# Attention maxima by pairs of PSUM banks, and the exponentials' ring cut from three banks to two

**Profiler page.** The page is one execution under the profiler, slowest core; times in us unless marked ns, Lnnn a source line. Parts: engine busy times, 40 slices in busy tenths (PEclk is TensorE's granted clock), DMA queues, the critical chain, the costliest instruction groups (busy, mean ns, idle before and its releaser), DMA issues.

```text
span 1014.2 us, 20738 instructions
## 1 busy us (share of the span) xinstructions
PE 845.1 (83%) x5138; PEld 557.5 (55%) x5139; DVE 662.5 (65%) x1886; ACT 568.6 (56%) x1262; POOL 435.4 (43%) x526
## 2 busy tenths in 40 slices
PE   4459999952388999999999999999974599999980
PEld 2139999951244545555555555455431298888870
DVE  6765555531486878877887888878657754444447
ACT  2466666630045766767676676767743765555540
POOL 4287777437610513306051422000111877777770
PEclk9659999985689999999999999999987599999995
DMA  9102222212312221212222131211021011111118
GB/s 330 40 16 68 65 64 65 63 45 69 85 43 66 56 79 49 84 48 74 65 62 80 46 87 47 66 45 45 2 56 28 11 53 49 52 52 52 50 52 249
DMA packets 55198, 67.31 MB, mean 66 GB/s; under 512 B 8416, under 2 KB 43488, under 8 KB 53040
## 3 DMA queue, kind: packets, MB, share of 16 engines
q1 hardware_dynamic: 46288, 48.60, 16.2%
q0 software_dynamic: 8864, 18.17, 6.3%
HBM read 41.71 MB, written 23.99 MB: 65 GB/s over the span
## 4 chain that ended last, share of the span: by engine, by line
PE 55%; POOL 14%; DMA 10%; issue 7%; DVE 6%; ACT 4%; SPq 3%; DVEq 0%; POOLq 0%; ACTq 0%
PE psum L902 11%; PE psum L911 10%; PE psum L922 10%; PE psum L834 8%; PE psum L845 7%; POOL y_rows L539 6%; POOL xs L531 6%; DMA qx<-qx 4%; DMA qx<-max_parts 3%; ACT tile_row L758 2%; DVE neg_max L1234 2%; PE psum L797 2%; PE psum L858 2%; DMA qk_rows<-k_parts 1%; ACT tile_row L756 1%
## 5 line engine op out<-in xcount | busy, mean ns | idle before, releaser
L1234 DVE TENSOR_REDUCE neg_max<-psum 128x1 f32<-128x512 f32 x512 | 326.3, 684 | 75.1 <-PE psum L902 74.9
L706 ACT ACTIVATE xn<-psum 128x512 f32<-128x512 f32 x512 | 278.2, 597 | 140.0 <-PE psum L911 138.6
L902 PE MATMUL psum<-kx,qx 128*128 128x512 f32 x512 | 233.5, 463 | 15.2 <-DMA qx<-qx 11.2
L911 PE MATMUL psum<-qx,kx 128*128 128x512 f32 x512 | 204.6, 405 | 2.2 <-ACT xn L706 1.2
L902 PEld LDWEIGHTS psum<-kx,qx 128*128 128x128 f32 x512 | 99.4, 195 | 148.5 <-DVE neg_max L1234 115.4
L531 POOL DMA_INDIRECT xs<-xn_rows,token x142 | 136.3, 960 | 71.1 <-PE psum L825 40.7
L834 PE MATMUL psum<-xsT,w_up 128*128 128x128 f32 x1136 | 158.9, 284 | 3.5 <-issue 0.2
L845 PE MATMUL psum<-w_all,hT 128*128 x1136 | 158.0, 282 | 0.1
L834 PEld LDWEIGHTS psum<-xsT,w_up 128*128 128x128 f32 x1136 | 141.1, 195 | 14.0 <-issue 9.0
L1177 DVE TENSOR_SCALAR hT<-psum,w_up 128x128 f32<-128x128 f32 x284 | 86.6, 347 | 93.8 <-PE psum L834 93.1
L673 ACT ACTIVATE hT<-psum,w_up 128x128 f32<-128x128 f32 x284 | 88.8, 363 | 105.0 <-PE psum L834 104.5
(11 more groups left out here) (133 smaller groups left out, 695.8 us busy)
## 6 DMA issues: line engine op xcount, KB each, us to landing
qx<-qk_rows SPq DMA_DIRECT2D x64, 128.0 KB
kx<-qk_rows SPq DMA_DIRECT2D x64, 128.0 KB
w_all<-in_experts SPq DMA_DIRECT2D x8, 578.0 KB, 8.5
y_slots<-ys SPq DMA_DIRECT2D x71, 64.0 KB, 1.5
xn_rows<-xn SPq DMA_DIRECT2D x16, 256.0 KB, 3.4
qk_rows<-q_parts SPq DMA_DIRECT2D x8, 512.0 KB, 2.8
qk_rows<-k_parts SPq DMA_DIRECT2D x8, 512.0 KB, 2.8
xn<-y_rows SPq DMA_DIRECT2D x16, 256.0 KB, 4.7
```

The source lines that it names most:

```text
L706: nc.scalar.activation(probs[:, c % 2, j, :], ps_st[place], ACT.Exp, scale=HD ** -0.5).then_inc(exp_sb, 1)
L902: nc.tensor.matmul(bank, qx[:, g, j, c * P:(c + 1) * P], kx[:, g, j, :], start=True, stop=True).then_inc(s_ps, 1)
L911: nc.tensor.matmul(ps_st[place], kx[:, g, j, c * P:(c + 1) * P], qx[:, g, j, :], start=True, stop=True).then_inc(st_ps, 1)
L1234: nc.vector.tensor_reduce(neg_max[:, g % 2, j, c:c + 1], bank, AX.X, ALU.max, negate=True).then_inc(s_max, 1)
```

**Starting point.**

| what | value |
|---|---|
| time, median of three runs | 1019.96 us (1019.65 to 1020.43) |
| the profiled execution: its time, its span | 1015.9 us, 1014.2 us |
| busy from 480 to 580 us (attention): PE, DVE, ACT | 98.26, 82.57, 68.54 us of 100 |
| granted TensorE clock there | 1.00 |
| one maximum (L1234), x512 | mean 684 ns; three in a row 1.88 us |
| one exponential (L706), x512 | mean 597 ns |
| steady distance of two starts of S and T matmuls (606.63, 606.86, 607.10 us) | 0.23 to 0.24 us |
| V (L922): distance to the start before and to the one after it (607.32, 607.65, 608.64 us) | 0.33 us, 0.99 us |
| the S after V: distance to the next start (608.64, 608.98 us) | 0.34 us |
| score loads that wait for DVE (L902, PEld), 400 to 780 us | 112 times, 82.1 us |
| DMA `qx<-qx` in the chain at 430.27 us | 8.13 us |
| V starts before and behind it in the chain | 420.50 and 440.50 us, five chunks apart |

**Reference program.**

```python
x = x + 0.5 * ffn(layernorm(x))
h = layernorm(x)
q, k, v = proj(Wq, bq), proj(Wk, bk), proj(Wv, bv)           # (8, 512, 16, 8)
scores = jnp.einsum('bqhd,bkhd->bhqk', q, k) / np.sqrt(8)
probs = jax.nn.softmax(scores, axis=-1)
out = jnp.einsum('bhqk,bkhd->bqhd', probs, v).reshape(B, S, 128)
x = x + jnp.einsum('bsh,oh->bso', out, Wo) + bo
x = x + 0.5 * ffn(layernorm(x))
```

**Patch.** The six banks are divided anew: two for `shifted`, four for `scores` as two pairs. Two score matmuls fill a pair, and one DVE instruction reduces 128x2x512 to two maxima; the semaphore `s_max` counts pairs. The two scores of a pair are now issued one after the other, and `values` goes behind the second `shifted` instead of the third, so that the order is S0 S1 T0 T1 V S2 S3 T2 T3 and then the spare task. A `shifted` matmul waits for the exponential two blocks before it. The copy of the accumulator on ACT moves from behind the third exponential of a unit to behind the second. The first two units, which run ahead of the loop, go through three pairs of banks.

```diff
-        ps_st = [psum[:, i, :] for i in range(RING)]
-        ps_s = [psum[:, RING + i, :] for i in range(RING)]
-        ps_first = [psum[:, i, :] for i in range(2 * RING)]
+        ps_st = [psum[:, i, :] for i in range(2)]
+        ps_s = [psum[:, 2 + 2 * i:4 + 2 * i, :] for i in range(2)]
+        ps_first = [psum[:, 2 * i:2 * i + 2, :] for i in range(3)]
...
-                nc.scalar.activation(probs[:, c % 2, j, :], ps_st[place], ACT.Exp, scale=HD ** -0.5).then_inc(exp_sb, 1)
+                nc.scalar.activation(probs[:, c % 2, j, :], ps_st[j % 2], ACT.Exp, scale=HD ** -0.5).then_inc(exp_sb, 1)
...
-                                if j == 2 and c == 0 and not (first and g == 0):
+                                if j == 1 and c == 0 and not (first and g == 0):
                                     acc_done(b - (g == 0), (g - 1) % G)
...
-                wait(pe, s_max, block - back + 1)
-                nc.tensor.matmul(bank, qx[:, g, j, c * P:(c + 1) * P], kx[:, g, j, :],
+                pair = 8 * (4 * b + g) + 2 * j + c // 2
+                banks = ps_s[c // 2] if first_at is None else ps_first[first_at // 2 % len(ps_first)]
+                if c % 2 == 0:
+                    wait(pe, s_max, pair + 1 - (2 if first_at is None else len(ps_first)))
+                nc.tensor.matmul(banks[:, c % 2], qx[:, g, j, c * P:(c + 1) * P], kx[:, g, j, :],
                                  start=True, stop=True).then_inc(s_ps, 1)
...
-                wait(pe, exp_sb, 64 * b + 16 * g + 4 * c + j - back + 1)
-                nc.tensor.matmul(ps_st[place], kx[:, g, j, c * P:(c + 1) * P], qx[:, g, j, :],
+                wait(pe, exp_sb, 64 * b + 16 * g + 4 * c + j - 1)
+                nc.tensor.matmul(ps_st[j % 2], kx[:, g, j, c * P:(c + 1) * P], qx[:, g, j, :],
                                  start=True, stop=True).then_inc(st_ps, 1)
...
                             for i in range(BT):
-                                if ahead:
+                                if ahead and i % 2 == 0:
                                     scores(b + (g + 2) // G, (g + 2) % G, c, i)
+                                    scores(b + (g + 2) // G, (g + 2) % G, c, i + 1)
                                 shifted(b, g, c, i)
-                                if i == 2 and c:
+                                if i == 1 and c:
                                     values(b, g, c - 1)
-                                elif i == 2 and not (first and g == 0):
+                                elif i == 1 and not (first and g == 0):
                                     values(b - (g == 0), (g - 1) % G, BT - 1)
...
-            def maximum(b, g, j, c, first_at=None):
-                dve.wait_ge(s_ps, 16 * (4 * b + g) + 4 * j + c + 1)
-                if first_at is None:
-                    bank = ps_s[ring(16 * g + 4 * j + c)[0]]
-                else:
-                    bank = ps_first[first_at % len(ps_first)]
-                nc.vector.tensor_reduce(neg_max[:, g % 2, j, c:c + 1], bank, AX.X, ALU.max, negate=True).then_inc(s_max, 1)
+            def maxima(b, g, j, c, first_at=None):
+
+                dve.wait_ge(s_ps, 16 * (4 * b + g) + 4 * j + c + 2)
+                banks = ps_s[c // 2] if first_at is None else ps_first[first_at // 2 % len(ps_first)]
+                nc.vector.tensor_reduce(neg_max[:, g % 2, j, c:c + 2], banks, AX.X, ALU.max, negate=True).then_inc(s_max, 1)
```

More of the change, by code:

```diff
@@ L66 @@
 DEN = HD
-RING = 3
 SPARE = {(0, 0): "turn_max", (0, 1): "turn_acc", (0, 2): "q", (0, 3): "k",
@@ L339, in tasks @@
             return what
[L341 to L347, removed]
         def done(n):
@@ L701, in exps @@
                 step = 16 * b + 4 * g + c
-                place, _ = ring(16 * g + 4 * c + j)
                 act.wait_ge(st_ps, 4 * step + j + 1)
@@ L716, in attention @@
                 high(0, 0)
-                high(0, 1, ps_first[0])
+                high(0, 1, ps_first[0][:, 0])
                 turn_x_out(1)
@@ L894, in scores @@
                     pe.wait_ge(qkx_in[g], QKX * (b + 1))
-                block = 16 * (4 * b + g) + 4 * j + c
-                if first_at is None:
-                    place, back = ring(16 * g + 4 * j + c)
-                    bank = ps_s[place]
-                else:
-                    bank, back = ps_first[first_at % len(ps_first)], len(ps_first)
-                wait(pe, s_max, block - back + 1)
-                nc.tensor.matmul(bank, qx[:, g, j, c * P:(c + 1) * P], kx[:, g, j, :],
+                pair = 8 * (4 * b + g) + 2 * j + c // 2
[3 more added lines that the diff above has]
+                nc.tensor.matmul(banks[:, c % 2], qx[:, g, j, c * P:(c + 1) * P], kx[:, g, j, :],
                                  start=True, stop=True).then_inc(s_ps, 1)
@@ L908, in shifted @@
                     pe.wait_ge(max_in[g], 16 * (b + 1))
-                place, back = ring(16 * g + 4 * c + j)
-                wait(pe, exp_sb, 64 * b + 16 * g + 4 * c + j - back + 1)
-                nc.tensor.matmul(ps_st[place], kx[:, g, j, c * P:(c + 1) * P], qx[:, g, j, :],
+                wait(pe, exp_sb, 64 * b + 16 * g + 4 * c + j - 1)
+                nc.tensor.matmul(ps_st[j % 2], kx[:, g, j, c * P:(c + 1) * P], qx[:, g, j, :],
                                  start=True, stop=True).then_inc(st_ps, 1)
@@ L930, in attention @@
                 project_qk(0, 0)
-                project_qk(0, 1, ps_first[0])
-                project_v(0, ps_first[1])
+                project_qk(0, 1, ps_first[0][:, 0])
+                project_v(0, ps_first[1][:, 0])
                 pe.wait_ge(qk_low, 1)
@@ L943, in attention @@
                         turn_max(0, 0)
-                pe.wait_ge(s_max, 2 * J * BT)
+                pe.wait_ge(s_max, J * BT)
                 def run(b, first, after):
@@ L1226, in v_done @@
                                         bvo[:, 0:1, :].to_broadcast([P, BT, D]), ALU.add).then_inc(v_sb, 1)
-            def maximum(b, g, j, c, first_at=None):
-                dve.wait_ge(s_ps, 16 * (4 * b + g) + 4 * j + c + 1)
-                if first_at is None:
-                    bank = ps_s[ring(16 * g + 4 * j + c)[0]]
-                else:
-                    bank = ps_first[first_at % len(ps_first)]
-                nc.vector.tensor_reduce(neg_max[:, g % 2, j, c:c + 1], bank, AX.X, ALU.max, negate=True).then_inc(s_max, 1)
+            def maxima(b, g, j, c, first_at=None):
+                dve.wait_ge(s_ps, 16 * (4 * b + g) + 4 * j + c + 2)
+                banks = ps_s[c // 2] if first_at is None else ps_first[first_at // 2 % len(ps_first)]
+                nc.vector.tensor_reduce(neg_max[:, g % 2, j, c:c + 2], banks, AX.X, ALU.max, negate=True).then_inc(s_max, 1)
             def split_high(b, g):
                 u = 4 * b + g
-                dve.wait_ge(s_max, 16 * u + 16)
+                dve.wait_ge(s_max, 8 * u + 8)
                 wait(dve, maxT_ps, u - 1)
@@ L1274, in attention @@
                 low(0, 0)
-                low(0, 1, ps_first[0])
-                v_done(0, ps_first[1])
+                low(0, 1, ps_first[0][:, 0])
+                v_done(0, ps_first[1][:, 0])
                 for j in range(BT):
@@ L1281, in attention @@
                     for j in range(J):
-                        for c in range(BT):
-                            maximum(0, u, j, c, 16 * u + 4 * j + c)
+                        for c in range(0, BT, 2):
+                            maxima(0, u, j, c, 16 * u + 4 * j + c)
                     if u == 0:
@@ L1311, in run @@
                                 split_low(b + (g + 1) // G, (g + 1) % G)
-                            for i in range(BT):
+                            for i in range(0, BT, 2):
                                 if ahead:
-                                    maximum(b + (g + 2) // G, (g + 2) % G, c, i)
+                                    maxima(b + (g + 2) // G, (g + 2) % G, c, i)
                                 if splits and ahead and c == 0 and i == 0:
```

**Effect.**

| | before | after |
|---|---|---|
| median (range) | 1019.81 us (1014.7 to 1020.43), 4 runs | 1034.29 us (1031.23 to 1035.51), 4 runs |
| span of the profiled execution | 1014.2 us | 1033.8 us |
| DVE busy with maxima (two in a row overlap) | 326.3 us; 512, mean 684 ns | 308.3 us; 256, mean 1220 ns |
| PE busy from 480 to 580 us, granted clock | 98.26 us, 1.00 | 97.95 us, 1.00 |

The account below looks back on a forecast made before the run. The prediction took TensorE's stream to set the attention's pace, with the exponentials' two banks adding a 3.49 us loop. 9.5 us plus 3.5 less 1.5 made 11.5 us more, about 1031 us, with 1021 to 1042 for 8 times in 10.

Parts of the forecast that it names:

- TensorE's stream bounds the attention, so shorter maxima buy little: Attention stage: TensorE is busy 98.26 of 100 us, so shorter maxima help only where DVE ends last.
- The loop through the second bank: From T1 to the next T1, waiting for the previous chunk's last exponential: 3.49 us, and no chunk can be shorter.
- T1 and the change to V: First part of the loop from T1 to the next T1, put at 0.33 us.
- The other terms: Rest of the loop: V 0.99, S2 0.34, S3 0.24, T2 to exponential 0.43, second 0.5 behind, 0.6 for it, 0.06 seen.
- Four chunks per sequence with little or no spare work: Main loop: four short chunks lose 0.44, 0.19, 0.32 and 0.31, together 1.26 us; 9.5 us over nearly eight sequences.
- the forecast floor: Shortest possible chunk, set by the loop from T1 to the next T1: 3.49 us.
- a loss ahead of the wait is absorbed: A fifth short chunk, ahead of the DMA wait (20.0 us for five chunks), costs nothing.
- The last eight chunks: Last two units, without scores: chunks of about 2.6 us wait for two banks, losing some 0.45 each, 3.5 us.
- The first two rounds of 16 maxima: First two units ahead of the loop, where DVE ends last: 16 pairs save about 1.5 us.
- The 0.1 us per pair: Time that a paired maximum on DVE was to save: some 0.1 us per pair.
- The way to the other side: Spare tasks cover exponentials, TensorE never waits, only shorter maxima count: 1017 us; faster by over 0.2% had chance 0.12.
- the loop's term: Loss of the main loop's short chunks over nearly eight sequences: 9.5 us.

**Why the prediction was right, and where a term was too small.**

(S, T and V are the matmuls of `scores`, `shifted` and `values`; a chunk has four S, four T and one V, in the new order S0 S1 T0 T1 V S2 S3 T2 T3, and then a spare task, a transpose, a projection or none. Chunk times are taken from V to V in the traces.)

The main cause of the measured outcome, 1019.81 to 1034.29 us, is that the exponentials have two PSUM banks instead of three. A `shifted` matmul must then wait for the exponential two blocks before it, and T1 waits for the last exponential of the chunk before. This makes a loop of 3.56 us, under which no chunk of the main stage goes; before, chunks without a projection took from 3.04 to 3.49 us. With the new matmul order and single maxima, the old division of the banks gave 1.0035 and the new one 1.0147 times the kernel before; the paired maxima themselves made no difference beyond the spread of the runs (1.0150 with them, 1.0147 without). The same loop shows in the run with the old banks and the new order: at the seam between two sequences its ring of three brings T1 back to a bank after two blocks, and that chunk takes 3.57 us, while other chunks without a spare task take 3.17.

- **TensorE's stream bounds the attention, so shorter maxima buy little: right.** DVE was busy 18 us less in all, and in the main loop no time came back. With every pair split again into two instructions the kernel took 1031.47 us, with pairs on the same chip 1031.14 us.
- **The loop through the second bank, forecast at 3.49 us: right in kind, 0.07 us too short.** The term that was mis-sized is T1 and the change to V, put at 0.33 us, the distance of two matmuls that wait for nothing. In the changed kernel's timeline the exponential ends at 614.50, T1's weight load starts at 614.55 and V at 614.98: 0.43 from T1 to V. Here the load that waits isn't hidden behind the matmul ahead of it. The other terms were right: 0.05 for the exponential's end to be seen (put at 0.06), 0.99 for V (614.98 to 615.97), 0.57 for S2 and S3 (put at 0.58), 0.43 from T2 to its exponential (612.98 to 613.41), 1.09 for two exponentials. The Trainium skill (TensorE: Matmul & The Clock Gate, section "Architectural detail: the array is 16× 32×32, not 1× 128×128") says that TensorE's queue can pull weight loads ahead of matmuls in flight. The trace agrees for unhindered matmuls, which follow each other every 0.23 us though a load takes 0.19; behind the wait it shows the load in the open.
- **Four chunks per sequence with little or no spare work (3.05 to 3.30 us) lose 1.26 us, the rest nothing, together 9.5 us: too small.** Because of the 0.07 us the usual chunk with a transpose, 3.49 us before and exactly on the forecast floor, lost 0.07 too, and the one that took 3.40 to 3.41 lost 0.15. From the first V to the 120th the two profiled executions took 13.42 and 17.57 us longer. In the first of these the chunks that had taken under 3.32 us lost 12.1 us and the longer ones 5.1; the chunk with the wait for the next sequence's DMA gave back 5.9, and the one behind it lost 2.2. In the other execution these last two were 4.9 each. That a loss ahead of the wait is absorbed was right: from the third sequence to the seventh the chunk with the wait shrank from 5.47 us on average to 5.07 and 5.18.
- **The last eight chunks, which have T and V but no S, lose 3.5 us: right.** Seven of them took 3.10 to 3.19 us instead of 2.60 to 2.71, and all eight lost 3.92 us. Of this the new order alone, with three banks, lost 0.91.
- **The first two rounds of 16 maxima, ahead of the main loop, where DVE ends last, win 1.5 us: wrong.** The 0.1 us per pair stood on no measured row. Eight pairs in a row took 9.15 us against 9.67 for sixteen single maxima, 0.065 per pair and half a microsecond per round. But a pair can start only when both of its matmuls are through, so that the first maximum began 1.22 us after the first score instead of 0.80. What is left is about 0.1 us per round.
- **The way to the other side, 1017 us if the spare tasks cover the exponentials: it didn't come.** (With the forecast's own gain of 1.5 us it would have been 1018.5.) They cover them only where they are long: the chunks with a projection of q or k kept their 3.9 us.

So the sum came out at 1031 us instead of 1034.29 (a rise of 11.5 us against 14.5): the loop's term was forecast at 9.5 us and measured 13 to 18, and the gain that was taken off again was not there.

That the new order of the matmuls is to blame for only a small part is shown by two runs. With the order alone, and three banks in both rings, the kernel was 1.0035 times the time before (1.0014 to 1.0056): the shortest chunk grew to 3.17 us, most of those with transposes stayed at 3.49. With the two banks alone, in the old order, it was 1.0244 times (1.0217 to 1.0271), as there a third `shifted` matmul waits for the first one's exponential within its own chunk. Going from three banks to two thus costs less in the new order. In the run with two banks alone one PSUM bank lies idle in the attention; the Trainium skill (Perfetto Trace Analysis, section "Matmul Optimizations") advises to use all eight banks for the sake of parallelism. The run agrees in its 1.0244, and the changed kernel shows what else counts: it uses all eight, and lost because a bank went from the ring of the exponentials, whose loop now sets the pace, to that of the scores.

**What to carry to other kernels.**

Where a matmul engine is nearly full, count for each ring of buffers the whole loop: matmul, reader, the release, and all that the fixed order puts between one use of a bank and its next. If the loop is shorter than the work between, the bank is spare; if it is as long, the next bank taken away is paid in every round. A faster instruction on an engine with slack is no reason to take a buffer from the engine that feeds the critical one. Even chunk times across unequal work are the sign of such a loop, also where the profile calls the engine busy.

**What the runs showed of the hardware.**

A maximum over two banks (128x1024) took 1220 ns against 684 for one (128x512). In a row, pairs come every 1.14 us (eight in 9.15) and single ones every 0.60 (sixteen in 9.67), so one instruction fewer saves only some 0.065 us per pair, far less than the 0.15 us by which two single durations exceed one double. A weight load whose matmul had to wait for a semaphore began 0.05 us after the exponential's end and put off V to 0.43 us after its own start, where two unhindered matmuls start 0.23 us apart and V follows the start before it by 0.33.
